# Order of the output products and the PSUM banks of attention 2's output in a fused two-attention and state-space kernel

## What was changed

Attention 1: tile 0's products over groups 0 to 2 are issued ahead of the last value product of group 3, tile 1's ahead of the sums, tile 2's between the sums and the spread; tile 3's stay behind the spread. Attention 2: the four output tiles go to banks 4 to 7. Tile 0 waits until the last entries have left banks 4 and 5, tiles 1 and 2 until bank 6 is copied, and tile 3, in bank 7, is done whole after the last normalization. The wait for the four adds moves from the top of the loop to behind the first step's scores of group 0, and the 62 entries of group 0 are laid over steps 1 to 12 where it was steps 0 to 12.

```diff
-               [(FIRST1 + 48, FIRST1 + 110, 0, KT - 1)], [(FIRST1 + 110, FIRST1 + 160, 1, KT - 1)], \
+               [(FIRST1 + 48, FIRST1 + 110, 1, KT - 1)], [(FIRST1 + 110, FIRST1 + 160, 1, KT - 1)], \
...
+        LAST1 = (max(ALONE0) - 1, max(ALONE0))
...
+            def project_out(wo, lo, hi, n, tiles=range(QT), first=0):
+                for i in tiles:
+                    for g in range(lo, hi):
+                        mm = pe.matmul(ps[:, first + i, 0:D], ctxn[:, g, i * P:(i + 1) * P], wo[:, g, :],
+                                       start=(g == 0), stop=(g == n - 1))
+                    if hi == n:
+                        mm.then_inc(s_o, 1)
+
             def group(b, gi):
...
                         scores(b, gi, t, between)
                     if t == 0 and 0 < gi < G0:
                         sums(b, gi - 1)
+                    if gi == 0 and t == 0:
+                        pe.wait_ge(s_fin, LEAD + b * QT)
                     if gi == 0 and t < KT:
                         project(b, V0[t], 7, V0[t - 1] if t else None)
+                    if gi == G0 - 1 and t == KT:
+                        pe.wait_ge(s_norm, LEAD + b * NG + G0 - 1)
+                        pe.wait_ge(s_p, (b * NG + G0) * KT * 2 - 1)
+                        project_out(wo0_s, 0, G0 - 1, G0, range(1))
                     if t >= 1:
                         times_v(b, gi, t - 1, between)
...
             with pe.Fori(0, B) as b:
 
-                pe.wait_ge(s_fin, LEAD + b * QT)
                 pe.wait_ge(s_conv, (b + 1) * NPIECE)
                 pe.wait_ge(s_vfix, 2 + 2 * b)
                 for g in range(G0):
                     group(b, g)
+                project_out(wo0_s, 0, G0 - 1, G0, range(1, 2))
                 sums(b, G0 - 1)
...
                 pe.wait_ge(s_p, (b * NG + G0) * KT * 2)
-                project_out(wo0_s, 0, G0 - 1, G0, range(1))
+                project_out(wo0_s, 0, G0 - 1, G0, range(2, 3))
                 spread(b, G0 - 1)
-                project_out(wo0_s, 0, G0 - 1, G0, range(1, QT))
+                project_out(wo0_s, 0, G0 - 1, G0, range(3, QT))
                 pe.wait_ge(s_norm, LEAD + b * NG + G0)
                 project_out(wo0_s, G0 - 1, G0, G0)
...
                 sums(b, NG - 1)
-                project_out(wo1_s, 0, G1 - 1, G1, range(1))
+                for e in LAST1:
+                    left(b + 1, e)
+                project_out(wo1_s, 0, G1 - 1, G1, range(1), 4)
                 spread(b, NG - 1)
-                project_out(wo1_s, 0, G1 - 1, G1, range(1, QT))
+                pe.wait_ge(s_ctxn, LEAD + b * NG + NG)
+                project_out(wo1_s, 0, G1 - 1, G1, range(1, QT - 1), 4)
                 pe.wait_ge(s_norm, LEAD + b * NG + NG)
-                project_out(wo1_s, G1 - 1, G1, G1)
+                project_out(wo1_s, G1 - 1, G1, G1, range(QT - 1), 4)
+                project_out(wo1_s, 0, G1, G1, range(QT - 1, QT), 4)
...
-                    nc.vector.tensor_tensor(xres[:, i, :], ps[:, i, 0:D], xres[:, i, :], ALU.add).then_inc(s_fin, 1)
+                    nc.vector.tensor_tensor(xres[:, i, :], ps[:, 4 + i, 0:D], xres[:, i, :], ALU.add).then_inc(s_fin, 1)
```

## The computation

```python
# x (16, 512, 256), ctx (16, 1601, 256), mask (16, 512, 1601), all float32 but the mask
# layer 0: 16 heads of width 16, mask, post-norm
Q, K, V = heads(x @ Wq.T + bq), heads(ctx @ Wk.T + bk), heads(ctx @ Wv.T + bv)
s = where(mask == 0, -1e9, Q @ K^T / 4)
x = layernorm((softmax(s) @ V) @ Wo.T + bo + x) * ln_g + ln_b
# layer 1: a Mamba-2 block, then cross attention with 8 heads of width 32
h = x + mamba2(rms(x))                 # in projection, conv, scan over 512 tokens, out projection
q, k, v = heads(ln(h) @ Wq1), heads(ctx @ Wk1), heads(ctx @ Wv1)
out = h + (softmax(q @ k^T / sqrt(32)) @ v) @ Wo1
```

## The kernel as it stood

| | us |
|---|---|
| median of 3 runs | 8531.65 (8529.68 to 8582.14) |
| profiled execution, own time | 8575.43 |
| its span | 8573.7 |
| TensorE busy | 7569.0 (88%) |
| VectorE busy | 5271.8 (61%) |
| ScalarE busy | 3404.6 (40%) |
| TensorE share of the chain that ended last | 69% |
| VectorE share of that chain | 12% |

### Profiler output for the unedited kernel

The page is one execution under the profiler, slowest core; times in us unless marked ns, Lnnn a source line. Parts: engine busy times, 40 slices in busy tenths (PEclk is TensorE's granted clock), DMA queues, the critical chain, the costliest instruction groups (busy, mean ns, idle before and its releaser), DMA issues.

```text
span 8573.7 us, 127838 instructions
## 1 busy us (share of the span) xinstructions
PE 7569.0 (88%) x36836; PEld 3405.5 (40%) x37156; DVE 5271.8 (61%) x12605; ACT 3404.6 (40%) x4278; POOL 1911.1 (22%) x1864
## 2 busy tenths in 40 slices
PE   3989889898998989989898898989989899898998
PEld 0343433434334353433534334343343434335343
DVE  3666565665666666666665656656666666666656
ACT  0424435343352434535244352433524345252443
POOL 3040130402203031130401304022030311304113
PEclk6989989898998989989899898989989899898998
DMA  3142230423314142231422304233141332314223
GB/s 72 27 80 38 40 67 12 80 38 51 58 22 75 30 64 54 36 56 27 78 40 37 67 14 80 38 49 60 21 76 30 59 57 36 55 30 73 45 36 62
DMA packets 230668, 422.29 MB, mean 49 GB/s; under 512 B 37209, under 2 KB 128251, under 8 KB 229769
## 3 DMA queue, kind: packets, MB, share of 16 engines
q1 hardware_dynamic: 227927, 413.21, 28.2%
q10 hardware_dynamic: 2048, 0.53, 0.0%
HBM read 191.17 MB, written 8.54 MB: 23 GB/s over the span
## 4 chain that ended last, share of the span: by engine, by line
PE 69%; DVE 12%; issue 8%; ACT 4%; DMA 3%; SPq 2%; POOL 1%; DVEq 1%; ACTq 0%; POOLq 0%
PE ps L1049 12%; PE ps L976 11%; PE ps L938 8%; PE ps L1019 7%; PE ps L1022 6%; DVE mx L1659 5%; PE ps L1024 3%; PE ps L1054 3%; PE ps L996 2%; ACT PR L1430 2%; PE ps L1205 2%; PE ps L1168 2%; PE ps L1259 1%; DVE ps L1694 1%; DMA qst<-qhl 1%
## 5 line engine op out<-in xcount | busy, mean ns | idle before, releaser
L1430 ACT ACTIVATE PR<-ps 128x1024 f32<-128x1024 f32 x2496 | 2501.8, 1023 | 2474.8 <-PE ps L1022 1249.3
L1630 DVE CUSTOM_DVE_ANT_0 ps<-ps,maskq 128x402 f32<-128x402 f32 x4203 | 2410.4, 588 | 1522.7 <-PE ps L976 1378.6
L1049 PE MATMUL ps<-PR,vbuf 128*32 128x512 f32 x9984 | 1343.3, 610 | 28.9 <-ACT PR L1430 24.0
L976 PE MATMUL ps<-kst,qst 96*128 96x402 bf16 (+1 forms) x3115 | 1020.5, 341 | 104.6 <-DVE mx L1630 74.4
L1659 DVE TENSOR_REDUCE mx<-ps 128x2 f32<-128x804 f32 x1024 | 934.0, 988 | 197.2 <-PE ps L996 195.1
L1022 PE MATMUL ps<-maskk,identb 128*128 128x512 bf16 x2592 | 984.4, 380 | 0.0
L996 PE MATMUL ps<-kst,qst 100*128 100x402 f32 x2048 | 754.3, 496 | 255.7 <-DMA qst<-q1hl 155.1
L1019 PE MATMUL ps<-qst,kst 99*128 99x512 bf16 x2496 | 916.8, 381 | 12.5 <-ACT PR L1430 5.2
L1024 PE MATMUL ps<-qst,kst 102*128 102x512 f32 x1664 | 767.3, 525 | 100.2 <-ACT PR L1430 70.8
L976 PEld LDWEIGHTS ps<-kst,qst 96*128 96x128 bf16 x3115 | 281.9, 97 | 1196.1 <-DVE mx L1630 828.8
L756 POOL MEMSET kst<- 96x252 f32 (+1 forms) x34 | 8.7, 255 | 3021.2 <-PE ps L1049 2974.2
(11 more groups left out here) (198 smaller groups left out, 7913.3 us busy)
## 6 DMA issues: line engine op xcount, KB each, us to landing
kst<-khl SPq DMA_DIRECT2D x300, 200.1 KB, 7.6
stage<-in_maskt SPq DMA_DIRECT2D x204, 256.0 KB
stage<-in_mask SPq DMA_DIRECT2D x204, 201.0 KB
kst<-khl SPq DMA_DIRECT2D x96, 402.0 KB, 8.6
kst<-khl SPq DMA_DIRECT2D x96, 398.5 KB, 11.3
ctxs<-in_ctxt SPq DMA_DIRECT2D x17, 1601.0 KB, 17.6
qst<-q1hl SPq DMA_DIRECT2D x96, 256.0 KB
win_s<-in_w_in SPq DMA_DIRECT2D x16, 1288.0 KB, 5.9
```

The lines of the kernel that those rows point to most:

```text
L976: pe.matmul(ps[:, bank, 0:w], QS[gi][0:KROWS, h, i * P:(i + 1) * P], KS[gi][0:KROWS, h, c0:c0 + w], start=True, stop=True).then_inc(s_raw, 1)
L1049: mm = pe.matmul(ps[32 * j:32 * j + 32, 6, :], l, PR[:, t % 2, j, :], start=(t == 0), stop=(t == KT - 1), tile_position=(0, 32 * j))
L1430: nc.scalar.activation(PR[:, t % 2, 2 * half:2 * half + 2, :], ps[:, bank:bank + 2, :], ACT.Exp, scale=scale).then_inc(s_p, 1)
L1630: nc.vector.tensor_tensor_reduce(src, src, maskq[:, i, c0:c0 + w], 1.0, -3.0e38, ALU.add, ALU.max, mx[:, c, h * QT + i:h * QT + i + 1]).th ...
```

## Measured

New time over old: 0.9966, so close to no change.

| | before | after |
|---|---|---|
| median of 20 runs, us | 8573.29 | 8530.2 |
| lowest and highest | 8529.57 to 8582.14 | 8520.56 to 8536.36 |
| span of the profiled execution, us | 8573.7 | 8528.9 |
| granted TensorE clock, mean | 0.918 | 0.924 |

The ratio of after to before is 0.9966, with a 95% interval of 0.9954 to 0.9978: the change is faster by 0.34%. The forecast of 8463 us was 0.992 of the 8531.65 us known then. The executions of before fall into two groups: six of the 20 took 8529.57 to 8531.73 us, which is the level of after, and the other 14 took 8569.57 to 8582.14 us. This is why the median of 20 runs is not that of the first three, and why the two medians alone would give 0.9950. The trace of before is of the longer group. Among the runs of before beside the experiments the shortest, 8530.70 us, had a mean granted clock of 0.926 and the longest, 8573.85 us, 0.919.

A forecast was written before the change was run, and what follows sets the result against it. TensorE, busy for 88% of the span, was taken to bound the kernel. Attention 1's end (2.9 us x 16 = 46 us) plus the loop's turn (1.5 us x 15 = 22 us) gave 68 us saved: 8463 us, range 8425 to 8505 us.

The forecast's parts named there:

- The end of attention 1: Attention 1's end, up to the first residual add: 2.06 + 0.8 = 2.9 us per element, times 16 = 46 us.
- 2.06 us of pauses filled: Attention 1's end: twelve partial products fall into TensorE gaps of 1.34 and 0.72 us, removing about 2.06 us of later work.
- 0.8 us, half of 1.6 us, from the clock: Behind attention 1's gaps: if fuller gaps leave the clock high, up to 1.6 us more comes; half counted.
- The loop's turn: Between elements: 1.5 us counted of the 2.91 us of two TensorE pauses, times 15 = 22 us.
- The pause of 1.94 us: Loop's turn: TensorE pause ended by the wait for four adds, yet also said to be ended by issue.
- an earlier start: Loop's turn: the scores may start a little earlier; part of the 1.5 us counted.
- The pause of 0.97 us in step 0: Group 0's first entries: this second pause goes with no entries in step 0; part of the 1.5 us counted.
- a remote danger: Group 0, strongest opposing case: five displaced entries each pay 0.97 plus 0.34 us, adding 105 us; time about 8604 us.

## Review

### Why the prediction was wrong

The sign was right and the gain was less than half of what was forecast: a ratio of 0.9966 was measured, where 8463 us of 8531.65 us (0.992) was said, and 8530.2 us lies above the range of 8425 to 8505 us. The main cause of what was gained: partial output products fill TensorE's two pauses at the end of attention 1. That stretch fell from 10.37 to 7.20 us per element, 1.80 us of it by the moved work, and with this part alone the kernel took 8510.11 us, a ratio of 0.9945. The main cause of what was lost again: laying the 62 raw-score entries of group 0 (the score products whose maxima VectorE reads) over 12 steps instead of 13 costs 1.34 us per element. With the entries back in step 0 (and the wait for the adds at the loop's top) the kernel took 8497.47 us, a ratio of 0.9921.

**The end of attention 1** was forecast at -2.9 us per element: 2.06 us of pauses filled and 0.8 us, half of 1.6 us, from the clock. Measured were -3.17 us. Without a low clock the stretch takes 9.00 us before and 7.20 us after, so the moved work brought 1.80 us; the other 1.37 us is clock. Before, the granted clock stood at the lower level, 1.2 GHz, in 13 of the 16 elements right behind the two pauses; after, TensorE runs without a pause, and it stays at the upper level in every element. Filling the pauses was enough for that: with ten products computed in the pauses and thrown away the stretch took 9.35 us in every element, and in the five traced kernels with the pauses filled the level never fell there. But the pauses alone do not bring the low clock. With only the entries moved they stayed, and the level fell behind them in 2 of 16 elements; with the banks, the wait and the entries changed and attention 1 as before, in 1 of 16. In that last kernel the stretch took 9.00 us on average, so the rest of the change had already taken the low clock away without the attention 1 part. The sum of the forecast came out near by luck: the moved work was put at 2.06 us and brought 1.80, the clock was put at 0.8 us, a mere halving, and gave 1.37. What else decides about the low stretch stays open. The Trainium skill, "TensorE: Matmul & The Clock Gate", Part 1, says that the clock gate goes by how busy TensorE has been recently; the traces agree as far as they go, as the level fell behind pauses of 1.34 and 0.72 us and never once they were filled.

**The loop's turn** was forecast at -1.5 us per element, out of pauses of 1.94 us at the turn and 0.97 us in step 0 of group 0. This is the step that failed. From the last exp of attention 2 to the next element's first exp the time fell from 13.60 to 13.48 us, and what step 0 gained was more than paid for in the steps behind: turn and group 0 together grew by 1.2 us. Two readings were wrong:

- The pause of 1.94 us did not belong to the wait for the adds. The profile put it down to issue, and the forecast said so, and still counted on an earlier start. TensorE's pause at the turn is 2.13 us with the wait and the old banks, 1.95 us with the wait and the new banks, 1.89 us with the new banks and the wait moved. With the new banks, the wait moved and attention 1 as before it is 1.80 us, so no kernel gained more than 0.33 us there. The profile names nothing that TensorE waits for in what is left. The Trainium skill, "Runtime: NRT & Kernel Launch", section Instruction fetch mechanics, says that a taken branch to a target outside the buffered pages forces a DMA fetch before execution goes on. The trace fits this: in the 5 us around the turn the DMA view shows four packets on the two instruction queues, and in 5 us inside attention 2, 23 us earlier, none. That TensorE waits for these packets is not shown; such packets also come singly within group 0, where TensorE has no pause of that length.

```profile
q14 instruction: 3, 0.02, 2.4%
q8 instruction: 1, 0.02, 1.3%
```

- The pause of 0.97 us in step 0 was counted as won, and the price of the entries moved out of step 0 only as a remote danger (five displaced entries at 1.3 us each, 105 us in all). That danger was put down to two entries in one slot; by the code no slot of either kernel holds two, and the steps get five or six entries where they had four or five. The steps show the price. Time from each step's first exp to the next one's, averaged over the elements:

```
step       0    1    2    3    4    5    6    7    8    9    10   11
before   4.43 4.99 4.98 4.40 4.57 4.76 4.98 4.40 4.57 4.57 5.31 4.98
after    2.78 5.15 4.98 4.98 4.98 5.60 4.67 5.15 4.98 4.97 5.30 4.57
```

VectorE's read of an entry (L1630) takes 588 ns on average. Five entries left step 0, and it became 1.65 us shorter, 0.33 us for each; in the other steps they added 2.82 us, 0.56 us for each, about one read. TensorE's idle time in step 0 fell from 0.69 to 0.00 us, and in the eleven steps behind it rose from 1.82 to 3.87 us: 1.36 us more in all, about the 1.34 us by which group 0 grew. In step 0 an entry was cheap; the likely reason, not tried by itself, is that the engines were still coming round the turn and TensorE had pauses there anyway. Changing only this number in the kernel before made group 0 60.58 us instead of 59.02 us and raised TensorE's wait for those reads from 154.7 to 180.0 us.

**The rest of the element** was taken as fixed. It differed between the eight traced kernels by up to 1.9 us per element (436.8 to 438.7 us, or 30 us over 16 elements) without one instruction of it being changed, and it goes with the granted clock: where the lower level held for 67.3 us of it on average it took 436.8 us, where it held for 73.6 us, 438.7 us, and the other kernels lie between in the same order. For the whole change it came to -0.6 us. So terms of 1 us per element can be read in their own stretch, and only roughly in the total: the kernel with the entries moved and nothing else did not come out slower, and the banks, wait and entries without the attention 1 part came out at 8538.16 us, a ratio of 0.9973, although the turn and group 0 grew by 1.1 us. From there the attention 1 part brought 8 us more, to 8530.2 us, where it brought a ratio of 0.9945 when put into the kernel before; so the gains of the parts do not add up, and how much of the 0.34% belongs to each part depends on which is put in first.

By the trace the sum is -0.12 + 1.34 - 3.17 - 0.6 = -2.6 us per element, -41 us in all, where -68 us was forecast. These 27 us are less than half of the 67 us between 8463 and 8530.2 us. The larger part is the starting point: the forecast took its pauses from an execution of 8575.43 us, with the low clock behind them, and subtracted them from the median of three runs, 8531.65 us. The median of 20 runs of the same kernel is 8573.29 us. What the shorter executions do differently is not known, as no trace of one was kept.

### What to carry to other kernels

Work that is independent and already complete is worth placing in the pauses of the bounding engine at a stage's end: it saves its own time, and there it kept the clock up as well. Before interleaved work is moved away from a spot, read what a piece costs where it stands and what it will cost where it goes; 0.33 us against 0.56 us per entry turned a freed step into a loss. Subtract a gain from the time of the execution in which it was read, not from another's. Where the idle time at a loop's turn is put down to issue, count nothing for removing a wait there.

### What the runs showed of the hardware that was not expected

- The turn of the loop costs TensorE about 1.9 us with the wait for the adds moved away and no other named by the profile. In the kernel before, VectorE returned to work 3.5 us after its last add, on average.
- Stretches of low clock come and go from element to element with the same instructions. In the kernel before (the first element left out), the elements with the lower level behind the two pauses (10.5 to 10.6 us for the end of attention 1) took 62.3 us for the raw scores of attention 2, with 31.6 us at the lower level; the two later elements without it took 9.00 us and 60.4 us, with 26.3 us at the lower level. One element takes 522 us in the first case and 515.3 or 518.5 us in the second. The two do not always go together: with only the entries moved, the fifth element took 9.00 us and 62.38 us.
- Low clock can turn up far from the edit. With the pauses filled by throwaway products the second group of attention 2, 250 us later, fell to the lower level for 3.4 us in every element and took 1.07 us longer. It is not the price of the clock won at the pauses: with the same pauses filled by moved products alone, in the kernel of 8510.11 us, that group took 60.90 us and did not fall in any element.
- The rest of an element, some 437 us, follows the time at the lower level closely. Over 112 elements of the eight traces it took 433.6 us on average where that level held for 58.0 us in it, 436.3 us at 64.9 us, 437.2 us at 68.3 us and 439.1 us at 75.1 us.
